# Two self-attentions with heads of 8: one head at a time against four heads side by side

## The chip, the core and the metric

The kernel runs on one core of a Trainium2 chip. Its engines run side by side, each with its own queue of instructions, and meet at semaphores: TensorE (PE in the profile, its weight loads PEld), VectorE (DVE), ScalarE (ACT), GpSimd (POOL), and SyncE (SP), which here only issues DMAs. The metric is the device time of one execution in microseconds; the median of three runs counts.

## The reference, cut to what matters

A decoder of twelve layers over 1024 tokens of 128 features runs one layer after another; each ends in a sum with its input and a layer norm. The change touches two of the twelve, the self-attentions of the second and third block (here l1a and l2a). Both have 16 heads of 8 features. l1a has normed queries and keys, scale 1 and a causal mask; l2a has rotated queries and keys, scale 1/sqrt(8) and no mask:

```python
# l1a
scores = jnp.einsum('bhnd,bhmd->bhnm', q_dir, k_dir)
scores = scores * (r_q * sq) * (jnp.swapaxes(r_k, -2, -1) * sk)
scores = jnp.where(mask, scores, -jnp.inf)
probs = jax.nn.softmax(scores, axis=-1)
out = jnp.einsum('bhnm,bhmd->bhnd', probs, v)
return out.transpose(0, 2, 1, 3).reshape(B, N, D) @ Wo.T
# l2a
scores = jnp.einsum('blhd,bshd->bhls', q, k) / math.sqrt(D_HEAD)
weights = jax.nn.softmax(scores, axis=-1)
out = jnp.einsum('bhls,bshd->blhd', weights, v).reshape(B, L, D_MODEL)
return out @ W_o.T
```

## The kernel before

Each layer is a phase of its own with its own buffers and semaphores; at the end of a phase all engines meet. Before either attention a short phase projects q, k and v for all heads at once, tokens on partitions (`project_tokens`, and the rest of `l1_attn` and `l2_attn`). Then `attention` (line 165) takes the heads one after another, two in the body of a loop, with the first pass of one head woven with the second pass of the head before (`together`).

The first pass of a head: POOL copies the head's q and k four times side by side into `q_s` and `k_s` and its v into `V` (lines 394 to 397); TensorE turns them (464, 476); ScalarE writes a float16 copy (612, 619) and VectorE what that leaves (679), so that one product over stacked high and low parts is precise. Scores of 128 queries by 512 keys go to a bank of `ring_a` (492, with a mask product at 495), VectorE takes each row's maximum (712), and minus the maxima is turned and added into `qa` as two rows (504, 765). The second pass: scores of 128 keys by 512 queries into `ring_b` (526, mask 531), ScalarE's exponential into `PR` (650), a float32 product of V with a column of ones (9 rows of output) into `oacc` (555), a copy into `OT` (783), the product with the head's output weights (572), a reciprocal of the sums and four scaled additions into `X` (788, 793).

The constants are made by POOL (`constants`, from line 325), and TensorE, ScalarE and VectorE wait for all of them at their start. No part of l1a or l2a is moved by DMA but the output weights.

A third attention in the same kernel, l0xs (`packed_attention`, line 1465), has heads of 8 too, over 6404 keys. It holds four key ranges of one head at partitions 0, 32, 64 and 96; SP gathers the parts with one small DMA each (1556, 1557) and places the rows of minus maxima (1565). Its turns are a product of `kh` by itself, which only keeps TensorE at work (1614), and two score products in two banks (1619), with one reduction over both (1765); its scores (1648) are followed by four float32 products with V, each to nine partitions of one bank (1660), a copy by ScalarE (1726) and the output (1669). It stands after l0b and before l0f, and the change leaves it as it is.

## Time and profile before

| | us |
|---|---|
| median of 3 runs (8895.48 to 8921.74) | 8907.22 |
| the profiled execution | 8986.15 |
| its span | 8984.4 |
| busy: PE 7603.8 (85%), DVE 5676.6 (63%), ACT 3545.5 (39%), POOL 3108.3 (35%) | |
| mean granted TensorE clock | 0.900 |

A line of the profile names the source line (L555), the engine, the operation and the tile written and read, then partitions by elements; a `*` joins the rows of a product and its columns. Busy times are shares of the whole span, over many stages with different limits, so the rows below are taken from the stages concerned. PEclk is the granted TensorE clock: 1.00 is 2.4 GHz, 0.50 is 1.2 GHz. The span starts at 0; l1a lies at 2654 to 3124 us and l2a at 4454 to 5013 us.

### The profile page before, as it was taken

Reading aid. Unit: us, or ns where it says so; the run is one execution under the profiler, and the core shown is the slowest. Engines: PE = TensorE matmul, PEld = TensorE weight load, DVE = VectorE, ACT = ScalarE, POOL = GpSimd, SP = SyncE. Lnnn points to the kernel's source line nnn. Section 1 sums busy time; section 2 is a strip of 40 time slices with the busy share of each in tenths; the row PEclk is TensorE's granted clock in tenths of the full one; section 3 lists DMA queues with packets and bytes.
Section 4 is the critical chain, followed back from the end, with each engine's and each line's share of the span. In section 5 each row is a group of like instructions: output and inputs, shape, how many; then the busy total and the mean of one; then the engine's idle time right before and its main releaser. Section 6 shows DMA issues by size and latency. Waiting matters only on the chain. (4 is left out here: it accounts for less than half of the span.)

```text
span 8984.4 us, 114843 instructions
## 1 busy us (share of the span) xinstructions
PE 7603.8 (85%) x39241; PEld 3316.8 (37%) x39241; DVE 5676.6 (63%) x9129; ACT 3545.5 (39%) x6078; POOL 3108.3 (35%) x2738
## 2 busy tenths in 40 slices
PE   7999899999678889999688799999999955677655
PEld 6777322222242234443322244334444321222344
DVE  3444688887445566665466566666666655988754
ACT  2222377777323334444233244444444421222311
POOL 1000000000000058888100388888888942000000
PEclk8878799999789999999899899999999976788856
DMA  1000000000000010110000110110110000000000
GB/s 31 1 1 1 15 8 8 8 8 4 30 1 0 2 50 14 40 39 1 16 0 0 26 39 28 40 39 14 40 39 28 12 10 3 1 1 0 1 2 11
DMA packets 59902, 137.14 MB, mean 15 GB/s; under 512 B 15339, under 2 KB 30195, under 8 KB 54804
## 3 DMA queue, kind: packets, MB, share of 16 engines
q1 hardware_dynamic: 59398, 130.72, 5.7%
q8 instruction: 279, 4.57, 0.2%
q14 instruction: 225, 1.84, 0.1%
HBM read 77.50 MB, written 33.95 MB: 12 GB/s over the span
## 5 line engine op out<-in xcount | busy, mean ns | idle before, releaser
L1041 POOL TENSOR_TENSOR l2x_acc<-l2x_acc,l2x_PR 128x512 f32<-128x512 f32 (+1 forms) x1440 | 1836.0, 1308 | 250.4 <-ACT l2x_PR L1276 245.8
L1276 ACT ACTIVATE l2x_PR<-l2x_ring_b 128x512 f32<-128x512 f32 x1632 | 910.6, 598 | 1028.7 <-PE l2x_ring_b L1148 1020.8
L1360 DVE TENSOR_REDUCE l2x_mx<-l2x_ring_a 128x1 f32<-128x1024 f32 x768 | 907.0, 1219 | 350.7 <-PE l2x_ring_a L1107 336.2
L1733 ACT ACTIVATE l0xs_PR<-l0xs_ring_b 128x512 f32<-128x512 f32 x1632 | 883.8, 601 | 431.7 <-PE l0xs_ring_b L1648 425.0
L1765 DVE TENSOR_REDUCE l0xs_mx<-l0xs_ring_a 128x1 f32<-128x1024 f32 x768 | 904.8, 1220 | 233.0 <-PE l0xs_ring_a L1619 227.1
L1041 POOL TENSOR_TENSOR l1x_acc<-l1x_acc,l1x_PR 128x512 f32<-128x512 f32 x720 | 917.1, 1307 | 122.9 <-ACT l1x_PR L1276 120.7
L1159 PE MATMUL l2x_oacc<-l2x_PR,l2x_V 128*64 128x512 f32 x3264 | 779.7, 603 | 0.0
L1276 ACT ACTIVATE l1x_PR<-l1x_ring_b 128x512 f32<-128x512 f32 x816 | 453.5, 598 | 539.3 <-PE l1x_ring_b L1148 535.1
L1148 PE MATMUL l2x_ring_b<-l2x_qb,l2x_kb_ones 66*128 66x512 f16 x1632 | 621.8, 381 | 0.0
L1147 PE MATMUL l2x_ring_b<-l2x_qa,l2x_ka 128*128 128x512 f16 x1632 | 620.8, 380 | 0.4 <-ACT l2x_PR L1276 0.4
L2015 POOL COPY l0f_w_s<-l0f_w_all 128x768 f32 x17 | 14.0, 822 | 1626.0 <-DMA l0f_w_all<-in_l0f_w 1383.8
L2900 PE MATMUL l3s_oacc<-l3s_PR,l3s_V 128*128 128x512 f32 x816 | 461.7, 651 | 128.9 <-DVE l3s_PR L3079 128.9
L1360 DVE TENSOR_REDUCE l1x_mx<-l1x_ring_a 128x1 f32<-128x1024 f32 x384 | 452.9, 1219 | 168.7 <-PE l1x_ring_a L1107 161.4
L1648 PE MATMUL l0xs_ring_b<-l0xs_qa,l0xs_ka 26*128 26x512 f16 x1632 | 493.2, 390 | 30.5 <-ACT l0xs_PR L1733 25.6
L1107 PE MATMUL l2x_ring_a<-l2x_ka,l2x_qa 128*128 128x512 f16 x1536 | 460.9, 381 | 30.4 <-DVE l2x_mx L1360 29.2
L1660 PE MATMUL l0xs_oacc<-l0xs_PR,l0xs_V 128*9 128x512 f32 x3264 | 450.9, 615 | 0.0
L2968 ACT ACTIVATE l3s_PR<-l3s_ring_b 128x512 f32<-128x512 f32 x408 | 243.4, 597 | 502.0 <-PE l3s_ring_b L2892 501.8
L1159 PE MATMUL l1x_oacc<-l1x_PR,l1x_V 128*64 128x512 f32 x1632 | 392.0, 606 | 0.0
L1159 PEld LDWEIGHTS l2x_oacc<-l2x_PR,l2x_V 128*64 128x64 f32 x3264 | 213.5, 137 | 436.5 <-issue 375.6
L3014 DVE MAX8 l3s_cand<-l3s_ring_a 128x8 f32<-128x128 f32 x1600 | 349.1, 284 | 17.0 <-PE l3s_ring_a L2872 14.7
L2513 POOL MEMSET l3k_ones<- 64x1 f32 x1 | 0.1, 92 | 1029.6 <-POOLq L88 1029.6
L1614 PE MATMUL l0xs_ring_a<-l0xs_kh 128*128 128x512 f16 x768 | 307.8, 401 | 49.5 <-DVE l0xs_mx L1765 44.3
(799 smaller groups left out, 13005.3 us busy)
## 6 DMA issues: line engine op xcount, KB each, us to landing
l2x_ka<-l2x_k_parts SPq DMA_DIRECT2D x28, 816.0 KB, 8.4
l2x_k_parts<-l2x_stage SPq DMA_DIRECT2D x84, 256.0 KB, 2.3
l2x_kb_ones<-l2x_k_parts SPq DMA_DIRECT2D x14, 816.0 KB, 13.3
l1x_ka<-l1x_k_parts SPq DMA_DIRECT2D x12, 816.0 KB, 8.2
l1x_k_parts<-l1x_stage SPq DMA_DIRECT2D x36, 256.0 KB, 2.3
l0f_w_all<-in_l0f_w SPq DMA_DIRECT2D x1, 6528.0 KB, 18.2
l1x_kb_ones<-l1x_k_parts SPq DMA_DIRECT2D x6, 816.0 KB, 13.1
l1x_ka<-l1x_stage SPq DMA_DIRECT2D x24, 128.0 KB
```

What stands on the lines that cost most here:

```text
L1041: eng.tensor_tensor(to, to, pr, ALU.add).then_inc(summed, 1)
L1107: mm = eng.matmul(slot[:, c:c + BANK], qa[:, h % 2, t * P:(t + 1) * P], ka[:, h % 2, o + c:o + c + BANK], start=True, stop=True)
L1147: eng.matmul(slot, ka[:, h % 2, ks], qa[:, h % 2, qs], start=True, stop=False)
L1148: eng.matmul(slot, kb_ones[:, h % 2, ks], qb[:, h % 2, qs], start=False, stop=True).then_inc(s_full, 1)
L1159: eng.matmul(oacc[half, :], V[:, h % 3, i, :], PR[:, (u * nkt + i) % NP_, :], start=i < 2, stop=i >= nkt - 2).then_inc(p_free, 1)
L1276: eng.activation(PR[:, k % NP_, :], ring_b[:, k % RB, :], ACT.Exp, scale=scale).then_inc(e_ready, 1)
L1360: eng.tensor_reduce(m[:, tt, c:c + 1], slot[:, :], AX.X, ALU.max).then_inc(a_free, 1)
L1648: eng.matmul(ring_b[:, k % RB, :], ka[r, b, j * P:(j + 1) * P], qa[r, b, hf * BANK:(hf + 1) * BANK], start=True, stop=True).then_inc(s_ful ...
L1660: mm = eng.matmul(oacc[32 * g:32 * g + e, :], V[:, kt, (u // 2) * e:(u // 2 + 1) * e], PR[:, (u * NKT + i) % NP_, :], start=i < G, stop=i ...
L1733: eng.activation(PR[:, k % NP_, :], ring_b[:, k % RB, :], ACT.Exp, scale=scale).then_inc(e_ready, 1)
L1765: eng.tensor_reduce(to, slot[:, :], AX.X, ALU.max).then_inc(a_free, 1)
L2900: eng.matmul(oacc[:, hf, :], V[:, kt, :], PR[:, k % NB, :], start=(kt == 0), stop=(kt == KT - 1)).then_inc(p_free, 1)
```

## The change

`token_attention` takes the place of `attention` in l1a and l2a. It works in 8 units: four heads (a = 0 to 3) by half of the queries. High and low parts of all heads are made at once: TensorE turns q and k for all 16 heads (16 turnings), ScalarE writes `qh` and `kh`, VectorE `ql` and `kl`. Then DMAs gather, for four heads, the parts qh, ql, qh against kh, kh, kl into 24 partitions of each quarter of `qa` and `ka` (24 small DMAs per batch of four heads). For the first batch SP issues the twelve of k and ScalarE the twelve of q; the other batches are gathered by SP, behind the rows of minus maxima of the unit before. A unit's maxima (`maxima`) and exponentials (`exps`) are woven by `due`, the maxima 16 exponentials ahead. The four heads' products with V go to partitions 0, 32, 64 and 96 of one bank. The division by the sums is done once per unit: the sums are turned (`turn_sums`), inverted and widened, turned back to 32 rows a head (`spread`), and multiplied in (`normalise`); one product per 128 queries then gives the output of four heads. In l1a scores, exponentials and V products on the diagonal leave out what lies above it, in steps of 128. Constants are waited for where they are first used, instead of by all engines at the start. All loops are written out.

The diff, cut:

```diff
@@ -1856,6 +1856,424 @@
+def token_attention(env, tag, scale, tok, w_out, causal):
+    nc, d, G, RK, A = env.nc, 8, 4, 24, 4
+    e = d + 1
+    CW = 2 * BANK
+    U = 2 * A
+    RB, NP_ = 3, 16
+    LAG, O_STEP, T_STEP, B_STEP, Y_STEP, LEAD = 4, 8, 10, 12, 15, 16
...
+    tiles, start = [], []
+    for u in range(U):
+        hf = u % 2
+        start.append(len(tiles))
+        for kt in range(4 * (hf + 1) if causal else NT):
+            for g in range(G):
+                tiles.append((u, kt, g, max(0, kt - 4 * hf) * P if causal else 0))
+    start.append(len(tiles))
+    def turns(u):
+        out = []
+        for qt in range(4 * (u % 2), 4 * (u % 2) + 4):
+            last = (qt + 1) * P if causal else S
+            out += [(qt, g, o, min(BANK, last - o)) for g in (0, 2) for o in range(0, last, BANK)]
+        return out
+    ends = [0]
+    for u in range(U):
+        ends.append(ends[-1] + len(turns(u)) + (u > 0))
+    n_stream = ends[-1] + 1
+    def due(k):
+        p = k + LEAD
+        for u in range(U - 1):
+            if p < start[u + 1]:
+                return ends[u + 1] + (ends[u + 2] - ends[u + 1]) * (p - start[u]) // (start[u + 1] - start[u])
+        return n_stream
...
+    def weave(stream, exps):
+        done = 0
+        for k in range(n_exp):
+            while done < due(k):
+                next(stream)
+                done += 1
+            next(exps)
...
+            @block.sync
+            def _(eng):
+                eng.dma_start(wo[:, :, :], w_out).then_inc(loaded, 16)
+                eng.wait_ge(ones_made, 1)
+                def gather(a, into):
+                    for g in range(G):
+                        rows = slice((4 * a + g) * d, (4 * a + g + 1) * d)
+                        for r, (q, k) in enumerate(((qh, kh), (ql, kh), (qh, kl))):
+                            at = 32 * g + r * d
+                            if 'q' in into:
+                                eng.dma_start(qa[at:at + d, a, :], q[rows, :]).then_inc(gathered[a], 16)
+                            if 'k' in into:
+                                eng.dma_start(ka[at:at + d, a, :], k[rows, :]).then_inc(gathered[a], 16)
+                eng.wait_ge(a_free, 2)
+                gather(0, 'k')
+                for u in range(U):
+                    a, hf = divmod(u, 2)
+                    eng.wait_ge(rows_ready, u + 1)
+                    for g in range(G):
+                        at = 32 * g + RK
+                        to = qa[at:at + 2, a, hf * BANK:(hf + 1) * BANK].rearrange("p (t c) -> p t c", c=P)
+                        eng.dma_start(to, m_rows[8 * g:8 * g + 8, u % 2, :]).then_inc(placed[u], 16)
+                    if hf == 0 and a + 1 < A:
+                        gather(a + 1, 'qk')
...
+                make(eng.memset(ka[:, :, :], 1.0))
+                eng.sem_inc(ones_made, 1)
+                make(eng.tensor_copy(ident16[:, :], env.ident[:, :]))
...
+                make(eng.memset(V[:, :, :, 0:1], 1.0))
+                make(eng.tensor_copy(V[:, :, :, 1:], tok["v"].rearrange("p t (h x) -> p t h x", x=d)))
+                make(eng.memset(pick[:, :], 0.0))
+                for g in range(G):
+                    make(eng.memset(pick[32 * g:32 * g + 1, g:g + 1], 1.0))
+                eng.sem_inc(const, 1)
...
+            @block.tensor
+            def _(eng):
...
+                def stream_rows(bank, n):
+                    for _ in range(n):
+                        eng.matmul(bank, kh[:, 0:P], kh[:, 0:BANK], start=True, stop=True)
+                def maxima():
+                    for u in range(U):
+                        a, hf = divmod(u, 2)
+                        if hf == 0:
+                            eng.wait_ge(gathered[a], 16 * 6 * G)
+                        for i, (qt, g0, o, x) in enumerate(turns(u)):
+                            slot = take()
+                            stream_rows(slot[:, 0:BANK], 3 if u == 0 else 1)
+                            masked = causal and o + x == (qt + 1) * P
+                            for b in range(2):
+                                r = slice(32 * (g0 + b), 32 * (g0 + b) + RK)
+                                mm = eng.matmul(slot[:, b * BANK:b * BANK + x], qa[r, a, qt * P:(qt + 1) * P],
+                                                ka[r, a, o:o + x], start=True, stop=not masked)
+                            if masked:
+                                for b in range(2):
+                                    at = b * BANK + x
+                                    mm = eng.matmul(slot[:, at - P:at], ident_bf[:, :], mask_q[:, :],
+                                                    start=False, stop=True)
+                            mm.then_inc(a_full, 1)
+                            yield
+                            if i == 0 and u > 0:
+                                minus_maxima(u - 1)
+                                yield
+                    minus_maxima(U - 1)
+                    yield
+                    def scores(k):
+                        u, kt, g, c = tiles[k]
+                        a, hf = divmod(u, 2)
+                        r = slice(32 * g, 32 * g + RK + 2)
+                        if k >= RB:
+                            eng.wait_ge(e_ready, k - RB + 1)
+                        if k == start[u]:
+                            stream_rows(ring_b[:, k % RB, :], 14 if u == 0 else 4)
+                            eng.wait_ge(placed[u], 16 * G)
+                        masked = causal and kt >= 4 * hf
+                        mm = eng.matmul(ring_b[:, k % RB, c:], ka[r, a, kt * P:(kt + 1) * P],
+                                        qa[r, a, hf * BANK + c:(hf + 1) * BANK], start=True, stop=not masked)
+                        if masked:
+                            mm = eng.matmul(ring_b[:, k % RB, c:c + P], ident_bf[:, :], mask_k[:, :], start=False, stop=True)
+                        mm.then_inc(s_full, 1)
+                    def values(k):
+                        u, kt = tiles[k][:2]
+                        if kt == 0:
+                            if u > 0:
+                                eng.wait_ge(o_ready, u)
+                            else:
+                                eng.wait_ge(cleared, 1)
+                        eng.wait_ge(e_ready, k + G)
+                        for j in range(k, k + G):
+                            _, _, g, c = tiles[j]
+                            eng.matmul(oacc[32 * g:32 * g + e, c:], V[:, kt, 4 * (u // 2) + g, :], PR[:, j % NP_, c:],
+                                       start=kt == 0, stop=j + G >= start[u + 1]).then_inc(p_free, 1)
...
+                    def turn_sums(u):
+                        eng.wait_ge(o_ready, u + 1)
+                        slot = take()
+                        for tt in range(4):
+                            mm = eng.matmul(slot[:, tt * G:(tt + 1) * G], OT[:, u % 2, tt * P:(tt + 1) * P], pick[:, :],
+                                            start=True, stop=True)
+                        mm.then_inc(a_full, 1)
+                    def spread(u):
+                        eng.wait_ge(rec_ready, u + 1)
+                        slot = take()
+                        for tt in range(4):
+                            mm = eng.matmul(slot[:, tt * P:(tt + 1) * P],
+                                            rec_wide[:, tt, :, :].rearrange("p g r -> p (g r)"), env.ident[:, :],
+                                            start=True, stop=True)
+                        mm.then_inc(a_full, 1)
...
+                    def output(u):
+                        eng.wait_ge(on_ready, u + 1)
+                        slot = take()
+                        for tt in range(4):
+                            mm = eng.matmul(slot[:, tt * P:(tt + 1) * P], ON[:, u % 2, tt * P:(tt + 1) * P], wo[:, u // 2, :],
+                                            start=True, stop=True)
+                        mm.then_inc(a_full, 1)
...
+                        u = tiles[k][0]
+                        i = k - start[u]
+                        scores(k)
+                        j = k - LAG - 3
+                        if j >= 0 and (j - start[tiles[j][0]]) % G == 0 and tiles[j][1] > 0:
+                            values(j)
+                        if i == LAG + 6:
+                            values(start[u])
+                        if i == T_STEP and u > 0:
+                            turn_sums(u - 1)
+                        if i == B_STEP and u > 0:
+                            spread(u - 1)
+                        if i == Y_STEP and u > 0:
+                            output(u - 1)
+                        if k == n_exp - 1:
...
+                for x in ("q", "k"):
+                    slot = take()
+                    for tt in range(NT):
+                        mm = eng.transpose(slot[:, tt * P:(tt + 1) * P], tok[x][:, tt, :], env.ident[:, :])
+                    mm.then_inc(a_full, 1)
+                eng.wait_ge(hi_ready, 2)
+                eng.wait_ge(a_free, 1)
+                stream_rows(ring_a[:, 0, 0:BANK], 24)
+                eng.wait_ge(const, 1)
+                eng.wait_ge(loaded, 16)
+                weave(maxima(), exps())
...
+            @block.scalar
+            def _(eng):
+                for u, to in enumerate((qh, kh)):
+                    eng.wait_ge(a_full, u + 1)
+                    eng.activation(to[:, :], ring_a[:, u, :], ACT.Copy).then_inc(hi_ready, 1)
+                eng.wait_ge(a_free, 2)
+                for g in range(G):
+                    for r, q in enumerate((qh, ql, qh)):
+                        at = 32 * g + r * d
+                        eng.dma_start(qa[at:at + d, 0, :], q[g * d:(g + 1) * d, :]).then_inc(gathered[0], 16)
+                for k in range(n_exp):
+                    u, kt, g, c = tiles[k]
+                    eng.wait_ge(s_full, k + 1)
+                    if k >= NP_:
+                        eng.wait_ge(p_free, k - NP_ + 1)
+                    eng.activation(PR[:, k % NP_, c:], ring_b[:, k % RB, c:], ACT.Exp, scale=scale).then_inc(e_ready, 1)
+                    if k - start[u] == O_STEP and u > 0:
+                        take_o(u - 1)
+                take_o(U - 1)
...
+            @block.vector
+            def _(eng):
...
+                def minus_maxima(u):
+                    slot = full()
+                    if u >= 2:
+                        eng.wait_ge(placed[u - 2], 16 * G)
+                    chain.did(eng.tensor_copy(m_rows[:, u % 2, :], slot[0:32, 0:P]))
...
+                        for i, (qt, g0, o, x) in enumerate(order):
+                            slot = full()
+                            s3 = slot.rearrange("p (b c) -> p b c", b=2)[:, :, 0:x]
+                            to = mx[:, u % 2, o // BANK, g0:g0 + 2, qt % 4]
+                            eng.tensor_reduce(to, s3, AX.X, ALU.max).then_inc(a_free, 1)
...
+                def invert_sums(u):
+                    slot = full()
+                    eng.reciprocal(rec[:, :, :], slot[:, 0:4 * G].rearrange("p (t g) -> p t g", g=G)).then_inc(a_free, 1)
+                    eng.wait_ge(a_free, uses)
+                    eng.tensor_copy(rec_wide[:, :, :, :],
+                                    rec[:, :, :].unsqueeze(3).to_broadcast([P, 4, G, 32])).then_inc(rec_ready, 1)
+                def normalise(u):
+                    slot = full()
+                    eng.wait_ge(o_ready, u + 1)
+                    if u >= 2:
+                        eng.wait_ge(y_done, u - 1)
+                    eng.tensor_tensor(ON[:, u % 2, :], OT[:, u % 2, :], slot[:, 0:BANK], ALU.mult).then_inc(on_ready, 1)
...
+                def add_y(u):
+                    slot = full()
+                    x = env.X[:, 4 * (u % 2):4 * (u % 2) + 4, :]
+                    eng.tensor_tensor(x, x, slot[:, 0:BANK].rearrange("p (t c) -> p t c", c=D), ALU.add).then_inc(y_done, 1)
...
-        attention(env, "l1a", H, d, 1.0, NT, tok=tok, w={"wo": t["l1a_wo"]}, causal=True)
+        token_attention(env, "l1a", 1.0, tok, t["l1a_wo4"], causal=True)
-        attention(env, "l2a", H, d, d ** -0.5, NT, tok=tok, w={"wo": t["l2a_wo"]})
+        token_attention(env, "l2a", d ** -0.5, tok, t["l2a_wo4"], causal=False)
...
-    a["l1a_wo"] = head_rows(f["L1_attn_Wo"].T, 16, 8)
+    def by_group(wo):
+        o = z(P, 4, D)
+        for g in range(4):
+            o[32 * g + 1:32 * g + 9] = wo.reshape(4, 4, 8, D)[:, g].transpose(1, 0, 2)
+        return o
+    a["l1a_wo4"] = by_group(f["L1_attn_Wo"].T)
     a["l2a_w"] = np.concatenate([f["L2_attn_W_" + c].T for c in "qkv"], 1)
-    a["l2a_wo"] = head_rows(f["L2_attn_W_o"].T, 16, 8)
+    a["l2a_wo4"] = by_group(f["L2_attn_W_o"].T)
```

## Rows read from the trace of the kernel before

**Rows 1.** Windows: length, busy PE, PEld, DVE, ACT, POOL (instructions), PEclk, DMA share, GB/s
```profile
2680.70:3111.70 431.00, 380.67 (x1606) 126.99 (x1606) 242.51 (x531) 149.38 (x253) 23.93 (x126) 1.00 0.00 0
4481.60:5000.90 519.30, 451.25 (x1611) 127.11 (x1610) 309.38 (x591) 187.55 (x316) 23.91 (x126) 1.00 0.00 0
```

**Rows 2.** Groups by line, l2a: busy us, mean ns, idle us before, releaser
```profile
L555 PE MATMUL l2a_oacc<-l2a_PR,l2a_V 128*9 128x512 f32 x512 | 257.3, 594 | 0.8 <-DVE l2a_OT L783 0.5
...
L650 ACT ACTIVATE l2a_PR<-l2a_ring_b 128x512 f32<-128x512 f32 x256 | 152.6, 596 | 321.5 <-PE l2a_ring_b L526 321.5
```

**Rows 3.** Groups by line, l0xs
```profile
L1660 PE MATMUL l0xs_oacc<-l0xs_PR,l0xs_V 128*9 128x512 f32 x3264 | 450.9, 615 | 0.0
...
L1765 DVE TENSOR_REDUCE l0xs_mx<-l0xs_ring_a 128x1 f32<-128x1024 f32 x768 | 904.8, 1220 | 233.0 <-PE l0xs_ring_a L1619 227.1 <-DVE l0xs_NM L1778 0.2
```

**Rows 4.** Timeline of l0xs, one lot: start us, us, engine, line, operation
```profile
1502.33 0.39 PE L1614 MATMUL l0xs_ring_a<-l0xs_kh 128*128 128x512 f16 x1
...
1502.65 0.39 PE L1619 MATMUL l0xs_ring_a<-l0xs_ka,l0xs_qa 24*128 24x512 f16 x2
...
1502.88 0.38 PE L1648 MATMUL l0xs_ring_b<-l0xs_qa,l0xs_ka 26*128 26x512 f16 x1
...
1503.18 1.04 PE L1660 MATMUL l0xs_oacc<-l0xs_PR,l0xs_V 128*9 128x512 f32 x8
...
1506.20 1.05 PE L1660 MATMUL l0xs_oacc<-l0xs_PR,l0xs_V 128*9 128x512 f32 x8
```

**Rows 5.** Timeline of l0xs, another lot, from V products to V products
```profile
1517.72 1.05 PE L1660 MATMUL l0xs_oacc<-l0xs_PR,l0xs_V 128*9 128x512 f32 x8
...
1520.45 1.05 PE L1660 MATMUL l0xs_oacc<-l0xs_PR,l0xs_V 128*9 128x512 f32 x8
```

**Rows 6.** Timeline of l0xs behind its last turn
```profile
2297.78 1.90 PE L1660 MATMUL l0xs_oacc<-l0xs_PR,l0xs_V 128*9 128x512 f32 x8
...
2301.43 1.90 PE L1660 MATMUL l0xs_oacc<-l0xs_PR,l0xs_V 128*9 128x512 f32 x8
```

**Rows 7.** Windows of l0xs: with turns, then behind the last, columns as above
```profile
1500.00:1600.00 100.00, 95.31 (x633) 22.64 (x630) 80.65 (x89) 71.69 (x134) 0.00 (x0) 1.00 0.04 6
...
2289.00:2293.00 4.00, 3.79 (x26) 0.78 (x23) 1.14 (x5) 3.55 (x8) 0.00 (x0) 1.00 0.01 2
...
2300.00:2310.00 10.00, 7.95 (x36) 0.89 (x33) 0.00 (x0) 6.19 (x12) 0.00 (x0) 0.50 0.01 2
```

**Rows 8.** Timeline of l0xs, one output
```profile
1533.50 1.16 PE L1669 MATMUL l0xs_ring_a<-l0xs_wo,l0xs_OT 128*128 128x129 f32 x8
```

**Rows 9.** Timeline, first DMA issues of l1a and l2a
```profile
2653.94 0.30 SPq L315 DMA_DIRECT2D l1a_wo_all<-in_l1a_wo  x1
...
4454.13 0.30 SPq L315 DMA_DIRECT2D l2a_wo_all<-in_l2a_wo  x1
```

**Rows 10.** Tiles l1a_PR and l2a_PR: ns min/median/max, first and last start us
```profile
L650 ACT ACTIVATE l1a_PR<-l1a_ring_b x192: 588/597/599, 2680.7 to 3111.1; 128x512 f32<-128x512 f32 x192
...
L650 ACT ACTIVATE l2a_PR<-l2a_ring_b x256: 588/597/598, 4481.6 to 5000.3; 128x512 f32<-128x512 f32 x128
```

**Rows 11.** Timeline: turning in l2a, then the lead-in of l0xs
```profile
4460.91 1.94 PE L464 MATMUL l2a_ring_a<-ident,l2a_q_s 128*128 128x128 f32 x8 [17.14 <-POOL l2a_V L397]
...
963.15 4.26 POOL L1579 MEMSET l0xs_ka<- 128x4992 f16 x1 [83.46 <-issue]
...
976.75 1.11 ACT L1718 ACTIVATE l0xs_qh<-l0xs_ring_a,l0xs_b_qk 128x1024 f16<-128x1024 f32 x1 [18.59 <-PE l0xs_ring_a L1695]
...
977.98 1.28 DVE L1822 SCALAR_TENSOR_TENSOR l0xs_ql<-l0xs_ring_a,l0xs_b_qk,l0xs_qh 128x1024 f16<-128x1024 f32 x1 [2.90 <-ACT l0xs_qh L1718]
...
993.62 0.84 SPq L1556 DMA_DIRECT2D l0xs_qa<-l0xs_qh  x1
...
1010.17 0.62 SPq L1557 DMA_DIRECT2D l0xs_ka<-l0xs_kl  x1
...
1012.36 0.61 PE L1614 MATMUL l0xs_ring_a<-l0xs_kh 128*128 128x512 f16 x1 [4.63 <-DMA l0xs_ka<-l0xs_kl]
```

140 lines of the change are left out of this document (added).

## The prediction

> **What bounds the kernel now.** I read the time of the two stages first, then what each engine waits for inside them, then a stage of the same kernel, l0xs, that already works on four quarters of the array at a time. The stages of the change run one after another with all else, so what they save leaves the total. From the first exponential to the last, l1a takes 431.0 us and l2a 519.3 us [rows 1]; TensorE is busy 87 to 88% of that with the clock at 1.00, VectorE 56 to 60%, ScalarE 35 to 36%. TensorE is the bound, and the groups by line show why: in l2a the products with V cost 257.3 us for 256 exponentials, 1.0 us each, for an output of nine rows, while ScalarE needs 0.596 us an exponential and sits idle 321.5 us waiting for scores [rows 2]. The nine rows use 9 of 128 columns of the array.
>
> The stage l0xs has the new layout: heads of 8, four products with V at partitions 0, 32, 64 and 96 of one bank. There 1632 exponentials cost 450.9 us of V products, 0.28 us each, and a reduction over 1024 scores costs VectorE 1.220 us [rows 3]. That stage is my scale.
>
> **The change part by part.** I call four exponentials with their V products a lot, and a pass over two heads' scores for the maxima a turn.
>
> *One lot with two turns.* l2a has 64 lots and 128 turns, two per lot, as l0xs has. In l0xs I read it from one V product to the next: 3.02 us [rows 4], TensorE without a gap. Where two scores follow each turn it is 2.73 us [rows 5]. The new weave issues 17 items per 32 exponentials, so turns fall before even steps in the first half of a unit (the 2.73 order) and before odd ones in the second (3.02): 2.87 us on average. Inside it, the warming product (kh by itself) leads a turn by 0.32 us, the turn's two products together take 0.23, a score up to 0.30, so a turn costs 0.55 [rows 4]. That leaves 2.87 - 1.10 = 1.8 to 1.9 us of TensorE for a lot without turns; ScalarE's four exponentials at 0.596 [rows 2] need 2.4, so 2.4 to 2.5 decides there, if the clock holds.
>
> *What each unit adds.* A unit is four heads and half of the queries; there are 8. It adds the sums turned, the reciprocals spread, the output (three times four float32 products of 128 columns, like the output at 1.1 us [rows 8]; before, l2a had an output per head and half, 32 of them, which go), the minus maxima (0.3) and four warming products (0.24 each): 4.6 us of TensorE. VectorE's part (about 3 us) lies beside it: VectorE needs 16 x 1.22 + 3 = 22.5 us of a unit of 28. ScalarE's copy of the output is 0.6. With 0.4 for waits in between I take 5.0 us a unit. The new waits (sums turned, reciprocals spread, rows placed, batch gathered) stand in TensorE's own order, so all scores and turns queued behind one wait too, and ScalarE and VectorE for them; between each of these steps and its wait lie two to three scores and a turn, some 2 us, for the 1.0 us that VectorE needs.
>
> *The clock behind the last turn.* No turn is left for the last 48 exponentials, 12 lots, of either stage. In l0xs the lot without turns takes 3.65 us [rows 6], at a granted clock of 0.50; after an output it came back to 1.00 for 4 us [rows 7]. So I take 9 lots at 3.65 and 3 at 2.5: 40 us.
>
> *Sum for l2a, first to last exponential:* 52 lots x 2.87 = 149; 6 units' extras 30; last 12 lots 40 and one unit's extras 5: 225 us against 519.3.
>
> *Lead-in.* Both stages begin with constants on POOL; today the first exponential comes 27.5 us after the stage's first DMA issue in l2a and 26.8 in l1a [rows 9, 10]. New: 16 turnings at 1.94 per eight, a copy of 1.11, a subtraction of 1.28 and their waits: 6.8 us. The 24 transfers of the first batch, 0.72 us apart in l0xs (first to 24th) and landed 2.2 us behind the last, are now issued by two engines, 12 each: 8.6 + 2.2 [rows 11]. The first turn is at 17.6 us. POOL's filling of ka with ones lies beside the turnings (4.26 us for 4992 columns, here 4096 [rows 11]), and its other constants beside the issues; uncovered they would cost some 5 us. Then 23 or 24 turns run ahead of the first score at 1.22 to 1.24 each, 29.5 us, and fourteen warming products, 3 us: 50 us. So each stage starts its exponentials 23 us later. ScalarE issues no DMA in the kernel before, so its price has no row: at SP's rate it is free beside SP's; if the two issue in turn, the split gains nothing and costs 8.6 us a stage; if it issues in half SP's time it changes nothing, since SP's twelve end last. I take the first, being the same instruction on another queue.
>
> *End of a stage.* Behind the last exponential come two more groups of four products (1.1 each [rows 8]) and two more VectorE passes over 512 columns (each under 0.7, about half of the 1.22 of [rows 3]), less three small additions: +3.5 us.
>
> *Other batches' parts behind rows.* SP issues a unit's four row transfers, then 24 of the next batch, 24 x 0.72 = 17 us, with what follows queued behind. In l2a the next need is over 20 us off. In l1a it is tight: 4 + 24 issues and the landing are 22.4 us, the next batch's first turn about 20 behind its unit's maxima: 2.5 us lost three times, 7 in all.
>
> *l1a.* 48 lots, 96 turns. A lot on the diagonal is narrower (62% on average): V products 0.65 (of 1.05 [rows 4]), four scores of 0.14, each with a mask product of 0.06. Each mask is a change between products of 26 rows and of 128: the switch from the warming product (128 rows) to the turn's (24) spaces starts by 0.32, where 512 columns without a switch take 0.22 to 0.23 [rows 4], so 0.10 a switch and two per score: 0.40 x 4 + 0.65 = 2.25 us. The Trainium skill (TensorEngine Tiling, section Key Properties) says that changing the tiling mode, not just the tile, drains TensorE; the 0.10 agrees with it, and a sum without the switches would come out 26 us lower. A masked turn is 0.65, the reductions at most 1.22. In order of the weave: 32 exponentials with 8 turns, 4 x 2.25 + 4 x 1.9 + 8 x 0.65 = 21.8; then 16 with 16 turns, VectorE's 16 x 1.22 = 20; these alternate. With the extras at 5: 27 + 20 + 32 + 20 + 32 + 20 = 151. The last 12 lots are 28 us at full clock (8 x 2.25 + 4 x 2.4) and 41 at half (scaled like [rows 6]); I take 36, since masks keep some activity, plus 10 of extras. With the 7: 204 us against 431.0.
>
> **Rivals.** *The clock falls in l1a's thin stretches.* There a lot has one turn, and neither case is in the trace: two turns per lot held 1.00, none fell to 0.50 [rows 7]. If the 16 full lots fall, 16 x (3.65 - 2.4) = 20 us; all 32, 32 x 1.75 = 56: about 8480. The Trainium skill (TensorE: Matmul & The Clock Gate, Part 1) makes the low clock the default that activity releases; by that rule too the thin stretches are where it would fall.
>
> *The clock stays at its low level through both stages.* Doubling the 2.87 lot in 52 lots of l2a is 149 us, and l1a's 36 lots some 110 at most: up to 8700, less where VectorE hides it; 8640. Against it: l0xs with the same lots at full speed [rows 4].
>
> *The four products with V don't share the array.* Then the change doesn't do what it says: 1.0 us an exponential again instead of 0.28, some 300 us over both stages, 8740. Against it: [rows 3].
>
> *The rows come late, and every unit runs one step after another.* This one ends slower. Place: the wait for a unit's placed rows before its first score, with SP's queue holding 24 transfers ahead of them. Price in l2a: 16 turns 20 us, row transfers 5, eight lots at the low clock's 3.65 [rows 6] 29, extras 7, 61 instead of 28, eight times: +264; l1a likewise +22 a unit, +176; and 19.5 (24 issues and landing) in each of eight units: +156. That is +596 against a gain of 469, 9035. It decides from 469/16 = 29 us more per unit. Against it: in l0xs the same queue order left the lots evenly spaced [rows 4].
>
> **How the numbers follow.** l2a: 519.3 - 225 - 23 - 3.5 = 268. l1a: 431.0 - 204 - 23 - 3.5 = 201. Together 469 us. The profiled execution took 8986.15 us (span 8984.4), so it would become 8517; it is 79 us above the median of 8907.22, and I carry the difference over whole: 8438 us.
>
> Chances: forecast 0.76 (own range 8385 to 8505: tails at full clock gain 25, shorter waits per unit some 20; waits of 1.5 us more per unit lose 24, split issue without gain 17, l1a's last lots at half clock 5), thin stretches 0.12, low clock throughout 0.05, products not shared 0.04, serial units 0.03. The range to 8530 takes in the first two: 8385 to 8530. What a measurement here can tell from no change is about 0.3%, 27 us; only the last rival, at 9035, is slower: faster 0.96, same 0.01, slower 0.03.
>
> **What would show it.** In the new trace: V products of a lot in about 1 us; lots in l2a 2.7 to 3.0 us apart; l2a's exponentials within 225 us, l1a's within 204; first exponentials 50 us into each stage; the granted clock 1.00 up to the last 48 exponentials and about 0.5 behind. Wrong would be waits for placed rows of over a few us a unit, a low clock earlier, TensorE idle for VectorE's reductions in l2a, or gathers that hold up turns there.

## The result, and the profile after

The changed kernel takes 8521.39 us in the median of four runs (8508.05 to 8597.67) against 8910.31 for the kernel before (four runs), a ratio of 0.9576 with a 95% interval of 0.9522 to 0.9629: faster. The forecast was 8438 in a range up to 8530; 0.9576 of 8910 is 8532, so the median lies just inside the range and the ratio just outside. The gain is 378 to 389 us, by the ratio and by the medians, where 469 were forecast. The profiled execution took 8597.67, its span is 8595.9, so span against span gives 8984.4 - 8595.9 = 388.5 us. The step that carried the difference between the profiled execution and the median over whole was sound: what sets the profiled execution apart lies in the first stage, l0a, which the change doesn't touch. Two timelines show it, the first issue of the stage behind l0a in the profiled execution of the changed kernel, and in another execution of the same kernel (the repeat below):

```profile
939.14 0.33 SPq L4437 DMA_DIRECT2D l0b_w<-in_l0x_w  x1
```

```profile
854.78 0.33 SPq L4437 DMA_DIRECT2D l0b_w<-in_l0x_w  x1
```

The windows of the changed kernel (columns as in [rows 1]: length, busy time of PE, PEld, DVE, ACT, POOL, then PEclk, DMA share, GB/s) answer to [rows 1]: l1a from first to last exponential, three pieces of its unit 3; l2a, two pieces around a fall of the clock, and one unit without a fall:

```profile
2704.40:2957.90 253.50, 245.47 (x1209) 84.99 (x1208) 86.89 (x122) 91.32 (x199) 0.00 (x0) 0.66 0.02 4
2795.40:2805.50 10.10, 10.07 (x42) 4.38 (x42) 1.54 (x5) 2.15 (x4) 0.00 (x0) 0.50 0.00 0
2805.60:2812.40 6.80, 5.71 (x39) 2.28 (x36) 4.66 (x7) 3.37 (x6) 0.00 (x0) 1.00 0.00 0
2812.50:2841.90 29.40, 29.40 (x123) 6.46 (x121) 15.68 (x18) 5.25 (x14) 0.00 (x0) 0.50 0.07 14
4357.50:4606.40 248.90, 228.55 (x1277) 66.75 (x1277) 144.36 (x161) 139.31 (x263) 0.00 (x0) 0.84 0.03 5
4383.00:4389.40 6.40, 5.77 (x38) 1.42 (x41) 5.27 (x5) 5.47 (x11) 0.00 (x0) 1.00 0.00 0
4389.40:4406.40 17.00, 17.00 (x68) 6.49 (x66) 6.68 (x9) 4.04 (x8) 0.00 (x0) 0.50 0.00 0
4418.60:4447.20 28.60, 26.48 (x174) 7.96 (x174) 21.74 (x24) 17.63 (x34) 0.00 (x0) 1.00 0.05 10
```

Read the column before the last two. Both attentions ran at 1.00 before; now l1a has a mean of 0.66 and l2a of 0.84. TensorE is at its lower level (1.2 GHz) for 174 of l1a's 253.5 us, since (1 - 0.66) x 2 x 253.5 is 172 and the records of the clock add up to 174. The fourth line shows it best: 29.4 us in which TensorE is busy without a gap and the clock stays at 0.50. The waits of ScalarE in l1a's window name TensorE too (columns: who waited for what, us in total, times, the longest):

```profile
ACT l1a_PR L2173 <- PE l1a_ring_b L2066: 156.1, 96, 39.5
ACT l1a_PR L2173 <- PE l1a_ring_b L2063: 45.0, 19, 4.9
```

Where the clock is up, the lots are what the forecast said. The V products of l2a in the timeline, first at 1.00 (unit 2), then without turns at 0.50:

```profile
4438.50 1.05 PE L2079 MATMUL l2a_oacc<-l2a_PR,l2a_V 128*9 128x512 f32 x8
...
4441.23 1.04 PE L2079 MATMUL l2a_oacc<-l2a_PR,l2a_V 128*9 128x512 f32 x8
...
4444.14 1.05 PE L2079 MATMUL l2a_oacc<-l2a_PR,l2a_V 128*9 128x512 f32 x8
...
4571.26 1.90 PE L2079 MATMUL l2a_oacc<-l2a_PR,l2a_V 128*9 128x512 f32 x8
...
4574.91 1.90 PE L2079 MATMUL l2a_oacc<-l2a_PR,l2a_V 128*9 128x512 f32 x8
```

Lots of 2.73 us, as [rows 5] has them, and of 2.91, where [rows 4] has 3.02; 3.65 at the low clock, as [rows 6] has it. A whole unit of l2a at 1.00 takes 28.5 us, where 8 x 2.87 + 5.0 = 28 was forecast. Stage by stage, in the profiled executions (lead-in from the stage's first DMA issue to its first exponential; end from the last exponential to the norm's variance):

| us | before | forecast | after |
|---|---|---|---|
| l1a lead-in / exponentials / end | 26.8 / 431.0 / 7.9 | 50 / 204 / 11.4 | 56.2 / 253.5 / 12.0 |
| l2a lead-in / exponentials / end | 27.5 / 519.3 / 7.9 | 50 / 225 / 11.4 | 53.2 / 248.9 / 11.0 |

l1a falls short by 56 us and l2a by 27, together 83 of the 469; 386 are left, and the other stages differ by 2.5.

The records of the granted clock also say when it falls. Here each fall of the two stages, as unit and us behind the unit's first exponential, in brackets how long the low level lasted, for the profiled execution and the repeat:

```
after   l1a  u0+2.3(31) u1+22.6(20) u2+3.9(10) u3+5.4(10) u3+22.4(55) u5+3.9(10) u5+21.0(14) u6+0.3(14) u7+2.6(10)
repeat  l1a  u0+5.3(10) u1+3.2(10) u1+20.3(14) u2+2.6(20) u3+3.3(10) u3+20.4(14) u4+2.7(20) u5+3.5(10) u5+20.6(14) u6+0.2(14) u7+2.6(10)
after   l2a  u0+4.6(3) u1+6.4(17) u4+5.9(17) u6+6.6(10) u6+23.7(31)
repeat  l2a  u0+4.6(17) u3+5.9(17) u5+6.6(10) u6+18.0(17) u7+3.3(10)
```

The falls have places. One is the start of a unit, 2 to 7 us in. One is l1a's odd units 20 to 23 us in: there the 16 diagonal exponentials begin, with a turn for each. One is the stretch behind the last turn (unit 6). My first rival put the falls into l1a's thin stretches. The units' starts lie in them, but the rest of such a stretch brings the clock back: in unit 3 it falls with the unit's start and is up again before the dense stretch begins (second to fourth window above). And l2a, with two turns in every lot, falls at its starts too. The first experiments still went by the rival as recorded; this reading grew with them.

Most of these places have a pause of TensorE just ahead of the fall. Where l1a's dense stretch begins it waits for the minus maxima, and then for a bank that VectorE frees (unit 3, first two lines). In l2a it waits for ScalarE's copy of the output, 5.7 us into each of the units 1 to 5, whether the clock then falls (unit 1, third line) or not (unit 2, fourth). Behind the last turn the wait is 2.3 us in both stages (shown further on).

```profile
2810.51 0.23 PE L2022 MATMUL l1a_ring_a<-l1a_ident,l1a_NM 128*32 128x128 f16 x1 [0.48 <-DVEq L2219]
...
2811.83 0.39 PE L2017 MATMUL l1a_ring_a<-l1a_kh 128*128 128x512 f16 x1 [0.61 <-DVE l1a_mx L2206]
...
4389.31 1.84 PE L2079 MATMUL l2a_oacc<-l2a_PR,l2a_V 128*9 128x512 f32 x8 [0.59 <-ACT l2a_OT L2166]
...
4424.89 1.04 PE L2079 MATMUL l2a_oacc<-l2a_PR,l2a_V 128*9 128x512 f32 x8 [0.59 <-ACT l2a_OT L2166]
```

### The profile page after: what moved, and what is told of

The parts are those of the page before. It is cut to its first block and busy times, and to the rows that moved or that the text cites. A ratio compares the mean times of both kernels' runs of the same rounds, so it can differ in the third digit from the quotient of the medians.

```text
span 8595.9 us, 109830 instructions
## 1 busy us (share of the span) xinstructions
PE 7309.4 (85%) x38796; PEld 3237.4 (38%) x38797; DVE 5389.4 (63%) x8299; ACT 3439.6 (40%) x5970; POOL 3057.4 (36%) x2446
```

## The experiments

Each edit is to the changed kernel. "Warming product" is `stream_rows`: kh by itself, 512 columns. Where scores get such products, they go into the score's own bank, just ahead of it; `i` counts the scores of a unit from 0, `k` those of the stage, `c` is the first column of a score on the diagonal, and each run has its own `n_warm`:

```diff
                         if k >= RB:
                             eng.wait_ge(e_ready, k - RB + 1)
+                        i = k - start[u]
+                        stream_rows(ring_b[:, k % RB, :], n_warm)
                         if k == start[u]:
```

Each run shows one execution in its trace. The exponentials of l1a, left as they were, took 253.5, 242.9 and 249.1 us in three of them (the profiled execution, the repeat, the run with two parts undone), so that a few us between two runs decide nothing.

**One per lot.** l1a `n_warm = i % 4 == 0`; l2a the same for the last 48 exponentials alone.

> One warming product (kh by itself, 512 columns) more per lot: in l1a ahead of every fourth score, in l2a ahead of every fourth of the last 48 scores alone. In the changed kernel l1a's exponentials take 253.5 us at a granted clock of 0.66, l2a's last two units 66.6 us at 0.67 and 0.72. Theory (the thin stretches let the clock fall, and a full-array product per lot holds it): l1a's mean clock from first to last exponential at 0.85 or more, the time 215 to 225 us (204 as forecast, and 48 products of 0.3 us); l2a's last two units 45 to 52 us. Rival (the masks and their switches keep the clock low whatever the turns do): l1a's clock stays within 0.60 to 0.72 and the time grows to about 275 us, 48 products at the low clock's 0.4 to 0.5 us. Rival (a fall depends on waits, not on the mix of products): the clock of neither stage moves by more than 0.05.

l1a, whole:

```profile
2624.80:2857.50 232.70, 224.47 (x1257) 86.39 (x1256) 86.37 (x122) 90.42 (x199) 0.00 (x0) 0.82 0.02 4
```

More products, and yet 21 us less than in the profiled execution and 10 less than in the repeat: the low clock costs more than the products. The theory had hoped for more (0.85, 225 us). l2a's last two units took 65.2 us against 66.6 (60.9 in the repeat), where 45 to 52 were expected: in the tail it was a miss, one product per lot did not hold the clock there.

**Two per lot; and l2a's unit starts.** l1a `n_warm = i % 2 == 0`; l2a `n_warm = u > 0 and 5 <= i <= 10`.

> In l1a two warming products more per lot, ahead of every second score. In l2a none in the last units' lots; instead one ahead of each of the 6th to 11th scores of every unit but the first, the place where the clock fell in units 1, 4 and 6 (units of 35.6 us against 28.5 where it held). Theory: l1a's clock 0.95 or more, the time about 230 us (204 and 96 products of 0.3 us less what lies in waits); l2a's units 1 and 4 at 30 us and clock 1.00, units 2, 3 and 5 at 29.5 to 30.5. Rival for l1a (masks): clock below 0.75 and 280 us or more. Rival for l2a (the fall comes from the pause at the copy of the output and what follows it, not from what is in front): units 1 and 4 still at a clock of 0.80 or less.

l1a 241.2 us at 0.84: no better than with one, a second miss. l2a's units 1 to 5 took 30.7 us each at 1.00, one of them:

```profile
4345.50:4376.20 30.70, 29.30 (x180) 8.92 (x179) 21.92 (x24) 18.05 (x34) 0.00 (x0) 1.00 0.03 6
```

Six products where the fall began removed it in all five units; they cost 2.2 us a unit. They also fill the pause: no gap over 0.2 us is left in that place.

**No masks; no warming products.**

```diff
-                            stream_rows(slot[:, 0:BANK], 3 if u == 0 else 1)
-                            masked = causal and o + x == (qt + 1) * P
+                            stream_rows(slot[:, 0:BANK], 3 if u == 0 else int(causal))
+                            masked = False and o + x == (qt + 1) * P
...
-                        masked = causal and kt >= 4 * hf
+                        masked = False and kt >= 4 * hf
```

> Two parts of the work are left out, one in each stage. l1a without the mask products, in turns and in scores (so nothing above the diagonal of the diagonal blocks is masked). l2a without the warming product of the turns, but for those of unit 0. l1a, theory of thin stretches: the clock stays at 0.75 or less, the time falls only by the mask products' own time (some 160 groups of 0.1 to 0.3 us: 20 to 45 us, to 210 to 230). Rival (masks and switches lower the clock): clock 0.90 or more, 180 us or less. l2a, theory: without warming products the clock stays at 0.50 behind unit 0 in most units, units of 38 to 42 us, 300 us or more in all. Rival (warming products only cost their time): the clock as before, units of 25 to 26 us, 225 us or less.

l1a, whole, and l2a, whole:

```profile
2629.70:2855.00 225.30, 200.51 (x984) 64.95 (x984) 85.50 (x122) 86.79 (x199) 0.00 (x0) 0.66 0.02 4
...
4251.60:4501.30 249.70, 220.98 (x1169) 62.63 (x1166) 143.71 (x161) 136.72 (x263) 0.00 (x0) 0.73 0.03 5
```

Without a single mask l1a's clock is the same 0.66, and it falls 20.5, 21.4 and 21.6 us into units 1, 3 and 5: masks and their switches are not what lowers it. l2a without the turns' products takes as long as with them (248.9), at a lower clock: they bring what they cost. Neither the theory's 300 us nor the rival's 225 came.

**Two parts of the change undone.** l2a's first batch sent by SP alone; in l1a TensorE waits for the constants ahead of its turnings.

```diff
-                gather(0, 'k')
+                gather(0, 'k' if causal else 'qk')
...
+                if causal:
+                    eng.wait_ge(const, 1)
+                    eng.wait_ge(loaded, 16)
                 for x in ("q", "k"):
...
-                for g in range(G):
+                for g in range(G if causal else 0):
```

> Two parts of the change undone, one in each stage. l2a: SP issues all 24 transfers of the first batch, ScalarE none. As the forecast has it, the first turn comes 8.6 us later (now 19.0 us behind the stage's first DMA issue) and the stage grows by as much. Rival (the two engines' transfers wait for each other, so that the split gained nothing): within 1 us of now. l1a: TensorE waits for all constants and the output weights ahead of its first turning, not behind the warming products. As the forecast has it (POOL's other constants lie beside the issues, uncovered they would cost some 5 us): first turn 3 to 7 us later. Rival (POOL is done by then anyway): no change, within 1 us.

The timeline of l2a's lead-in in the changed kernel, with both queues, then with SP alone (stage's first issue, first and last of the transfers, first reduction):

```profile
4304.25 0.33 SPq L1950 DMA_DIRECT2D l2a_wo<-in_l2a_wo  x1
...
4310.23 0.69 ACTq L2159 DMA_DIRECT2D l2a_qa<-l2a_qh  x1
4310.27 1.52 SPq L1961 DMA_DIRECT2D l2a_ka<-l2a_kh  x2
...
4318.57 0.69 SPq L1961 DMA_DIRECT2D l2a_ka<-l2a_kl  x1
...
4323.29 1.23 DVE L2206 TENSOR_REDUCE l2a_mx<-l2a_ring_a 128x2 f32<-128x1024 f32 x1 [12.50 <-PE l2a_ring_a L2036]
```

```profile
4208.64 0.33 SPq L1950 DMA_DIRECT2D l2a_wo<-in_l2a_wo  x1
...
4214.62 0.74 SPq L1959 DMA_DIRECT2D l2a_qa<-l2a_qh  x1
...
4230.16 0.62 SPq L1961 DMA_DIRECT2D l2a_ka<-l2a_kl  x1
...
4234.40 1.23 DVE L2209 TENSOR_REDUCE l2a_mx<-l2a_ring_a 128x2 f32<-128x1024 f32 x1 [19.26 <-PE l2a_ring_a L2036]
```

First reduction 19.0 us in with both, 25.8 with one: the split is worth 6.7 us, not 8.6, since 24 issues of SP alone take 16.2 us (0.67 apart) and twelve beside ScalarE's twelve 9.0 (0.75 apart). The constants waited for at the start move l1a's first reduction from 19.9 to 27.9 us, 8.0, not "some 5":

```profile
2556.35 0.33 SPq L1950 DMA_DIRECT2D l1a_wo<-in_l1a_wo  x1
...
2564.43 3.67 PE L2140 MATMUL l1a_ring_a<-ident,l1q_qkv 128*128 128x128 f32 x16 [21.27 <-POOLq L2001]
```

**Where it fell.** Behind the last turn TensorE has nothing in its queue but the minus maxima, which wait for VectorE. In the changed kernel's l1a the last turn, the minus maxima and the next score stand so:

```profile
2910.33 0.28 PE L2041 MATMUL l1a_ring_a<-l1a_mask_q,l1a_ident_bf 128*128 128x128 bf16 x2
...
2912.89 0.23 PE L2022 MATMUL l1a_ring_a<-l1a_ident,l1a_NM 128*32 128x128 f16 x1 [2.28 <-DVEq L2219]
...
2914.02 0.39 PE L2063 MATMUL l1a_ring_b<-l1a_qa,l1a_ka 26*128 26x512 f16 x1
```

From here on they are held back by six exponentials, so that scores fill the 2.28 us:

```diff
-        return n_stream
+        return n_stream - (p < start[U - 1] + 6)
```

l1a `n_warm = i % 4 == 0 or c >= 256`, and one product, not three, ahead of unit 0's turns; l2a `n_warm = i % 2 == 0 and k >= n_exp - 48 or u > 0 and i in (6, 8, 10)`.

> Warming products where the clock fell in the two runs before, and the last unit's minus maxima held back by six exponentials (behind the last turn TensorE waited some 2.3 us for VectorE with nothing else in its queue, and the clock fell right behind). l1a: one product per lot and one ahead of every score of 256 columns or fewer; one instead of three ahead of unit 0's turns. l2a: one ahead of the 7th, 9th and 11th score of every unit but the first, and two per lot in the last 48 exponentials. Theory (pauses and narrow products let the clock fall, full-array products in these places hold it): l1a's clock 0.92 or more from first to last exponential, time 215 to 222 us (232.7 with one per lot); l2a's clock 0.95 or more, units 1 to 5 at 29.3 to 30 us, the last two units together 53 to 56 us, 230 us in all (248.8 unchanged). Rival (only what is added everywhere helps): l1a 0.85 or less. Rival for the lead-in (three products ahead of a turn were needed): l1a's turns up to the first exponential take longer than the 36 us of the unchanged kernel; theory: 32 us or less, since the narrow reductions of unit 0 take less than the products.

l2a 237.0 us at 0.93; its units 1 to 5 took 29.2 us at 1.00, so three products do as well as six; the last two units 59.3 where 53 to 56 were expected. l1a missed: 252.3 us at 0.78, with 55 us at the low level from 18 us into unit 1. Its turns up to the first exponential took 35.5 us, which decides nothing on the lead-in.

**Held back, and nothing else in l2a.** l1a `n_warm = i % 4 == 0 or u > 0 and 5 <= i <= 10`.

> The same holding back of the last unit's minus maxima, and l2a without any other edit: no warming product more. So l2a's last two units tell what the pause alone does. Theory A (the pause behind the last turn makes the clock fall in the tail): the last two units take 55 us or less at a clock of 0.9, against 66.6. Theory B (lots without turns let it fall by themselves, as the forecast had it): the fall only comes later, 62 to 67 us. l1a: one product per lot, and one ahead of each of the 6th to 11th scores of every unit but the first. If the unit's start is the place that matters: clock 0.90 or more and about 222 us; if narrow products elsewhere matter as much: 0.82 to 0.86 as with one per lot, 230 to 238 us.

l2a's last two units:

```profile
4454.50:4508.60 54.10, 47.06 (x271) 14.51 (x271) 15.49 (x21) 34.49 (x66) 0.00 (x0) 0.87 0.00 1
```

54.1 us against 66.6 (60.9 in the repeat): theory A; the pause was the main cause in the tail. Behind the last turn a fall of 6.8 us is left, where it was 31 us (17 in the repeat). The whole of l2a took 249.1 us all the same, since three units' starts fell. l1a 224.9 us at 0.89, near the case of the unit's start; no fall at the start of units 1 to 7 is left, those at 20.6 to 21.5 us into odd units are.

**The starts alone.** l1a `n_warm = 5 <= i <= 10`, l2a `n_warm = i in (6, 8, 10)`, held back.

> Warming products at the units' starts alone, with the last minus maxima held back: l1a one ahead of each of the 6th to 11th scores of every unit, none per lot elsewhere; l2a one ahead of the 7th, 9th and 11th score of every unit, none in the tail. Theory of the starts (the clock falls at the pause and the narrow products where a unit begins, and thin stretches alone don't let it fall): l1a 0.85 or more from first to last exponential, 215 to 228 us; units 2 to 7 at 0.95. Theory of the thin stretches (my rival as recorded: lots with one turn fall by themselves): l1a at 0.75 or less and 235 us or more, with falls inside units 3, 5 and 7. l2a: units 1 to 5 at 29.2 us; the last two units 53 to 56 us as with the tail's own products, if the pause was the cause there, 62 or more if lots without turns fall by themselves.

l1a's unit 3 up to its fall and behind it; l2a, whole:

```profile
2704.90:2724.10 19.20, 18.08 (x114) 7.03 (x113) 8.88 (x13) 11.16 (x20) 0.00 (x0) 1.00 0.00 1
2724.10:2753.80 29.70, 29.70 (x125) 6.59 (x123) 15.68 (x18) 5.20 (x13) 0.00 (x0) 0.50 0.07 14
4281.50:4507.90 226.40, 212.74 (x1301) 62.61 (x1300) 145.21 (x161) 141.65 (x263) 0.00 (x0) 0.97 0.03 5
```

l2a comes to 226.4 us, 225 forecast, its last two units to 50.5 with three products at each start and none else: lots without turns hold the clock there, but for one fall of 3.4 us. Against the run before, whose l2a differs by these products alone, 24 of them take 23 us off. l1a fits neither account (249.0 us at 0.73): its thin stretch, the first of the two lines, runs at 1.00 with one turn per lot, and the fall comes where the dense one begins, behind the same two pauses of 0.48 and 0.61 us.

**All places.** l1a `n_warm = i % 4 == 0 or 4 <= i <= 10`, two products ahead of unit 1's turns; l2a the starts, the tail and the last unit.

> All places together. l1a: one warming product per lot, one ahead of each of the 5th to 11th scores of every unit (unit 0 too), two instead of one ahead of unit 1's turns. l2a: one ahead of the 7th, 9th and 11th score of every unit, two per lot in the last 48 exponentials, one ahead of the 5th to 13th score of the last unit; the last minus maxima held back in both. Theory (these are the places where the clock fell): l1a's clock 0.95 or more, 213 to 222 us; l2a's 0.97 or more, 226 to 232 us. Rival (which products stand before a fall matters less than chance, and new falls come elsewhere): l1a 0.85 or less or l2a 0.90 or less.

l2a 228.3 us at 0.99. l1a missed again, 246.0 us at 0.79, with three falls left, all 18.8 to 19.4 us into units 1, 3 and 5. One product per lot did not help there this time, though it had in the first run; what is left to change is the stretch itself.

**Even pace.** l2a as with the starts alone. l1a's turns are spread evenly; `n_warm = 5 <= i <= 10 or k >= n_exp - 48 and i % 4 == 0`.

```diff
     def due(k):
+        if causal:
+            return min(n_stream, 27 + 19 * k // 36)
         p = k + LEAD
```

> l1a: the turns are spread evenly over the exponentials (27 items ahead, then 19 per 36 exponentials) in place of 8 turns per 32 and 16 per 16; one warming product ahead of each of the 6th to 11th scores of every unit, and one per lot in the last 48. In the runs before, what falls remained began in the stretches of 16 turns per 16 narrow exponentials with their masks (2666.8, 2745.3 and 2806.7 us with all places together), or in the stretches with one turn per lot. Theory (the uneven mix is the cause: l2a, with two turns per lot throughout, holds the clock once its units' starts are filled): l1a's clock 0.92 or more, 203 to 216 us, and some 3 us more of lead-in for two or three turns more. Rival (l1a's narrow, masked products don't hold the clock at any pace): 0.80 or less and 235 us or more. Rival (even pace makes a next batch's gather late: its first turn comes when the pair's first scores do): TensorE waits for transfers, 5 us or more at each of three batches. l2a as with the starts alone: 225 to 230 us.

l1a, whole, its unit 1, the 10 us ahead of the next fall, and what that costs at the start of unit 2:

```profile
2637.10:2858.20 221.10, 220.29 (x1261) 82.50 (x1260) 86.87 (x120) 93.07 (x199) 0.00 (x0) 0.85 0.02 5
2653.40:2687.10 33.70, 33.61 (x214) 12.23 (x213) 18.33 (x24) 16.38 (x34) 0.00 (x0) 1.00 0.06 13
...
2679.90:2689.90 10.00, 10.00 (x73) 3.79 (x74) 5.49 (x10) 4.24 (x11) 0.00 (x0) 1.00 0.01 2
...
2689.90:2717.20 27.30, 27.30 (x113) 10.41 (x112) 8.41 (x13) 5.09 (x13) 0.00 (x0) 0.50 0.00 1
```

Units 1, 3 and 5 now stay at 1.00 to their end, 33 us against 45 to 52 in the changed kernel; no wait for a transfer shows among the waits between the first and the last exponential, so the rival of late gathers is out. The even pace takes the pauses of the dense stretch away too (no gap over 0.2 us is left there), so this run doesn't tell which of the two mattered. The falls that are left are at the starts of units 2, 4 and 6, behind the narrow lots, and need no pause: TensorE was busy for 10.00 of the 10.00 us ahead of each (third line for the first).

**Even pace without products.** The same `due`, l1a's `n_warm = 0`.

> l1a at the same even pace, without any warming product beyond those of the kernel. If the pace is what matters: clock 0.85 or more, 205 to 220 us. If the units' starts matter too, as in l2a: falls at the starts, clock 0.65 to 0.80, 225 to 245 us. l2a the same as in the run beside it, and as with the starts alone: 225 to 230 us.

225.0 us at 0.75: no fall 18 to 23 us into a unit, five at starts. Units 1 and 5 were at the low level there already, so it is unit 3 that shows it. Pace and starts are two matters. l2a repeated 224.3 us.

**The version that follows, and the changed kernel again beside it.** l1a at even pace with `n_warm = 5 <= i <= 10 or c >= 256` and two products ahead of unit 1's turns, l2a `n_warm = i in (6, 8, 10)`, held back.

> The version that follows from the runs. l1a: even pace, one warming product ahead of each of the 6th to 11th scores of every unit and ahead of every score of 256 columns or fewer (with even pace the clock fell only behind the narrow lots at an odd unit's end), two ahead of each of unit 1's turns; l2a: one ahead of the 7th, 9th and 11th score of every unit; the last minus maxima held back. Theory: l1a's clock 0.95 or more from first to last exponential, 195 to 205 us (three falls of some 14 us each gone from 221.1, 8 products of 0.22 us more per unit), that is the forecast's 204; l2a 224 to 229 us, the forecast's 225. Over the whole kernel some 70 us less than the change unedited: a ratio to the kernel before of 0.948 to 0.952. Rival (the falls move elsewhere): l1a 0.85 or less, 220 us or more, ratio 0.952 to 0.957.

> The changed kernel as it is, once more beside the version of this call. Expected: l1a's clock 0.62 to 0.72 and 245 to 256 us, l2a's 0.80 to 0.90 and 240 to 250 us, ratio to the kernel before 0.955 to 0.960. If l1a's clock comes out over 0.80, single looks at one execution are worth less than I took them for.

l1a and l2a of this version, then of the repeat:

```profile
2621.60:2835.30 213.70, 212.71 (x1303) 79.26 (x1302) 87.04 (x120) 92.87 (x199) 0.00 (x0) 0.95 0.02 5
...
4232.20:4456.30 224.10, 210.18 (x1301) 61.05 (x1300) 145.15 (x161) 141.50 (x263) 0.00 (x0) 0.97 0.03 6
```

```profile
2629.00:2871.90 242.90, 235.56 (x1209) 85.59 (x1208) 86.12 (x122) 91.08 (x199) 0.00 (x0) 0.70 0.02 4
4264.70:4510.20 245.50, 225.38 (x1277) 64.38 (x1276) 144.37 (x161) 139.54 (x263) 0.00 (x0) 0.85 0.03 5
```

8460.39 us (six runs) against 8514.06 for the changed kernel (six) and 8923.45 for the one before (eleven): ratios of 0.9478 (0.9447 to 0.9509) and 0.9547 (0.9511 to 0.9584). With a mean clock of 0.95 and 0.97 in the two stages the gain is 8923 - 8460 = 463 us, near the forecast's 469. Some of that nearness is luck: 140 more products are paid for, and l2a's tail takes 35 us where 45 were summed. The repeat's 242.9 us for l1a lies just below the 245 to 256 expected of it. l1a's 213.7 is above the 195 to 205 expected: one fall is left, at the start of unit 4, which took 29.4 us where unit 2 took 20.3.

## Why the prediction missed

What the change does to the work was read rightly. The step that failed is the clock: the forecast had the low level behind the last turn alone, and it came at units' starts and in l1a's dense stretches as well. Step by step:

*What bounds, and the sharing of the array.* As read: four heads' V products take 1.05 us together, not 4 x 1.0, so the rival in which they don't share the array is out. So is the one with units one after another, 61 us each: a unit of l2a took 28.5, and TensorE is busy 97% of l1a's exponentials and 92% of l2a's.

*Lot, turn, extras.* Near at 1.00: 28.5 us for a unit of l2a against 28. l1a's 16 exponentials with 16 turns, forecast 20 us by VectorE, took 20.4 with one product per lot at 1.00 (lots of 5.16, 5.10, 5.05, 5.05). That was luck, for not VectorE but TensorE sets this time, being busy 20.32 of the 20.36 us, VectorE 14.86:

```profile
2724.69:2745.05 20.36, 20.32 (x130) 6.70 (x130) 14.86 (x18) 6.53 (x16) 0.00 (x0) 1.00 0.10 21
```

The switch was priced about right. In l1a's last lots at 1.00 the V products of the changed kernel and of the run without masks stand as follows:

```profile
2950.30 1.05 PE L2079 MATMUL l1a_oacc<-l1a_PR,l1a_V 128*9 128x512 f32 x8
...
2952.98 1.04 PE L2079 MATMUL l1a_oacc<-l1a_PR,l1a_V 128*9 128x512 f32 x8
```

```profile
2849.03 1.05 PE L2079 MATMUL l1a_oacc<-l1a_PR,l1a_V 128*9 128x512 f32 x8
...
2850.92 0.33 PE L2063 MATMUL l1a_ring_b<-l1a_qa,l1a_ka 26*128 26x384 f16 x1 [0.41 <-ACT l1a_PR L2173]
...
2851.18 1.05 PE L2079 MATMUL l1a_oacc<-l1a_PR,l1a_V 128*9 128x512 f32 x8
```

The lots are 2.68 and 2.15 us apart, but in the second TensorE waits 0.41 us for ScalarE (middle line), so its own time there is 1.74. The difference of 0.94 us is 0.24 per score for mask and switches, where the sum had 0.06 + 2 x 0.10 = 0.26. With the product at 0.06 that is an estimated 0.09 us a switch. It agrees with the drain of the Trainium skill's rule (TensorEngine Tiling (Array Packing), section Key Properties), which the prediction set beside its 0.10. But leaving the switches out would lower the sum by 16 us, not 26: in 12 of the 32 lots on the diagonal it takes VectorE's 20 us.

*The clock: the step that failed.* The forecast put the low clock behind the last turn alone (9 lots at 3.65) and summed units 0 to 5 of l1a and l2a at 1.00, since lots of two turns held it in [rows 7]. In l1a these six units took 210 us (2704.4 to 2914.6), 151 forecast, plus 7 for gathers that never waited; its last two took 43 where 46 were summed. In l2a they took 182 us, 48 x 2.87 + 25 = 163 forecast: two units of 35.6 instead of 28.5 are 14 of it. Of the 83 us 73 lie between first and last exponential, and with the clock held (213.7 and 224.1 us, together 438) all but 9 of these are back. The first rival, 8480, had the right stage, and the right size by luck (20 to 56 us, 49.5 measured in the exponentials): 89 of the 174 us at the low level began in the dense stretches, and the thin ones with one turn per lot ran at 1.00 from unit 1 to unit 6 once the starts were filled. What the runs show in its place: the clock falls at the units' starts, which products there removed in 29 of 30 of l2a's units 1 to 5 (six runs with three products a unit), while 11 of 25 fell in the five runs without; and where l1a packs 16 narrow exponentials with 16 turns, 18 to 23 us into its odd units: in nine of the ten runs at the kernel's own pace (all but the one with one product per lot), in none of the three at the even pace.

What about these places lowers the clock is not settled, as the edits that helped took pauses away too. All 25 units of l2a without the products have the pause of 0.59 us, and none of the 30 with them has a gap over 0.2 there. At the even pace the pauses of the dense stretch are gone along with its crowding. A pause is not enough by itself: 14 of the 25 units held through theirs, and the run with one product per lot held the clock through pauses of 0.26 and 0.61 us. Nor is it needed: three starts of l1a at the even pace fell without one. Why one start falls and the next doesn't stays open.

*The tail.* The sum was near (44.9 us behind l2a's last turn; 40 and 5 of extras forecast), but not for its reason. In l0xs the low clock followed the last turn, and I took the missing turns for the cause. Here a pause of 2.3 us stands there too, and with the minus maxima held back it takes 36.9 us with nothing else changed in l2a, and 32.7 with three products at the starts as well. In l0xs no wait between the last turn and the fall, at 2273.2, is longer than 0.68 us, so what lowered the clock there stays open.

The Trainium skill (TensorE: Matmul & The Clock Gate, section HAM oscillation — how this bites in real kernels) puts such falls down to gaps in which TensorE idles. The tail agrees: the pause of 2.3 us went, and the long fall with it. The starts of l1a at the even pace don't: three fell behind 10.00 of 10.00 us in which TensorE was busy. Nor does the time at the low level behind a fall: TensorE was busy 29.40 of 29.40 us at 0.50.

*Lead-in.* 50 forecast, 53.2 and 56.2 measured. First turn 17.6 forecast, first reduction at 19.0 and 19.9: the transfers came as summed (10.8 us from the first issue to the landing of the last, 11.0 measured in l2a), but the turn itself with its three warming products takes 2.0 us ahead of its reduction. The rest is the turns, 36.3 us in l1a and 34.2 in l2a against 32.5.

*Other batches behind rows.* 7 us forecast in l1a, none measured; no wait for a transfer stands among TensorE's waits in that stretch. *End of a stage:* 11.4 forecast, 12.0 and 11.0. *The own range* of 8385 to 8505 is wider than the terms named for it, which give 8393 to 8484.

## What to carry to other kernels

When an edit shortens TensorE's work, the clock is a term of the sum in every stretch, not only where work runs out: price the sum at both levels, and look first at each unit's start, at each place where TensorE's queue ends in a wait, and where narrow products are packed together. Spread side work evenly over the main work rather than in bursts, and hold back a step that only waits until other work stands behind it. A rule read from one stage ("without turns the clock falls") need not hold in another. List the waits ahead of each fall before naming the mix, and remember that a product added to keep TensorE at work fills a wait too.
